# New issue orders on four engines, five denominators and three low parts by GpSimd, one warming product instead of ten

## What was changed

The order of the instructions on VectorE, ScalarE, GpSimd and TensorE is written anew. Five denominators (units 0, 1, 4, 5, 6) are added by GpSimd; their backward scan then writes on-chip SBUF in place of PSUM. The low parts of hidden pairs 1 to 3 are made by GpSimd, which reads a copy that ScalarE makes of the hidden values. The numerator of the last unit is added by VectorE. The last three key tiles come in one load, and so does the dense weight. One of the ten warming products remains. Lines of "..." leave out unchanged lines; some indentation is cut.

```diff
...
 ht_lo = sb("ht_lo", [P, PAIRS, 2 * NEAR], F32R)
+ht = g
 y_sb = eu[:, 0:CT, :].rearrange("p (t a) n -> p t (a n)", t=TT)
...
 x_in, ga_in, lb_in, router_in = (sem(n) for n in ("x_in", "ga_in", "lb_in", "router_in"))
-k_in = [sem(f"k_in{i}") for i in range(CT)]
-w0_in = [sem(f"w0_in{i}") for i in range(CT)]
+k_in = [sem(f"k_in{i}") for i in range(2)]
+w0_in = sem("w0_in")
 wa_in = [sem(f"wa_in{i}") for i in range(CT)]
...
 last_sq = sem("last_sq")
+ht_copied, pool_htlo_done = sem("ht_copied"), sem("pool_htlo_done")
+last_num_done = sem("last_num_done")
+pool_den_done = sem("pool_den_done")
...
+den_on_pool = (0, 1, 4, 5, 6)
+def two_sided_of(s):
+    return f[:, s, 0, :] if s in den_on_pool else ps[:, unit_bank[s], 0:NEAR]
 def col(t, s):
     return t[:, s:s + 1]
+def ht_of(q):
+    return ht[:, q].rearrange("p a t -> p (a t)")
...
 def _(sp):
     sp.dma_start(k_all[:, 0:HEAD + NEAR], k_d[:, 0:HEAD + NEAR]).then_inc(k_in[0], 16)
-    for ct in range(1, CT):
-        part = slice(HEAD + ct * NEAR, HEAD + (ct + 1) * NEAR)
-        sp.dma_start(k_all[:, part], k_d[:, part]).then_inc(k_in[ct], 16)
+    sp.dma_start(k_all[:, HEAD + NEAR:], k_d[:, HEAD + NEAR:]).then_inc(k_in[1], 16)
     sp.dma_start(far_k[:], far_d).then_inc(far_in, 16)
...
     sp.dma_start(ga[:], ga_d).then_inc(ga_in, 16)
-    for ct in range(CT):
-        sp.dma_start(w0[:, ct, :], w0_d[:, ct, :]).then_inc(w0_in[ct], 16)
+    sp.dma_start(w0[:], w0_d).then_inc(w0_in, 16)
     for q in range(PAIRS):
...
     def clamp(ct):
-        dve.wait_ge(k_in[ct], 16)
+        dve.wait_ge(k_in[min(ct, 1)], 16)
         V.tensor_scalar(g[:, ct, 0, :], k_sb[:, ct, :], CLAMP, None, ALU.min).then_inc(kc_done, 1)
...
     def cut(s):
         l, ct = divmod(s, CT)
-        dve.wait_ge(k_in[ct], 16)
+        dve.wait_ge(k_in[min(ct, 1)], 16)
         V.tensor_scalar(eu[:, s, :], k_sb[:, ct, :], wu[:, 1, l, ct:ct + 1], CLAMP, ALU.add, ALU.min
...
             dve.wait_ge(far_valued, s - 1)
+        if s == CT:
+            dve.wait_ge(cond0_last, 1)
+        elif s == CT + 1:
+            dve.wait_ge(ratio_done, 2)
         dve.wait_ge(log_dec_done, 1)
...
         d = col(dec, s).broadcast_to([P, NEAR])
+        if s == CT:
+            dve.wait_ge(ratio_done, 1)
+        elif s == CT + 1:
+            dve.wait_ge(x1_done, 2)
+        elif s > CT + 1:
+            dve.wait_ge(cond1_done, s - CT)
         dve.wait_ge(scaled_done, s + 1)
         dve.wait_ge(far_valued, s + 1)
-        two_sided = ps[:, unit_bank[s], 0:NEAR]
+        two_sided = two_sided_of(s)
         V.tensor_tensor_scan(two_sided[:, ::-1], d, f[:, s, 0, ::-1], far_state[:, l, 0, ct:ct + 1],
...
+    def last_numerator():
+        dve.wait_ge(euv_done, UNITS)
+        dve.wait_ge(bwd_done, 2 * UNITS)
+        num = f[:, UNITS - 1, 1, :]
+        V.tensor_tensor(num, num, euv[:, UNITS - 1, :], ALU.add).then_inc(last_num_done, 1)
     def ratio(s):
...
     def ratio(s):
         dve.wait_ge(inv_done, s + 1)
-        dve.wait_ge(num_done, s + 1)
+        if s == UNITS - 1:
+            dve.wait_ge(last_num_done, 1)
+        else:
+            dve.wait_ge(num_done, s + 1)
         V.scalar_tensor_tensor(to, inv, 1.0 / DEN_MIN, f[:, s, 1, :], ALU.min, ALU.mult).then_inc(ratio_done, 1)
...
     count_experts()
+    cut(0)
     clamp(0)
-    cut(0)
+    limit()
+    decays()
+    forward(0, 0)
+    clamp(1)
     cut(1)
-    limit()
-    clamp(1)
-    decays()
+    forward(0, 1)
     one_minus_decays()
-    forward(0, 0)
-    forward(0, 1)
+    forward(1, 0)
+    clamp(2)
+    one_minus_squares()
+    cut(2)
+    log_decays()
+    forward(1, 1)
     clamp_far(0)
-    clamp(2)
-    log_decays()
-    cut_x()
+    clamp(3)
     far_args(0)
     far_args(1)
-    one_minus_squares()
-    clamp(3)
-    forward(1, 0)
-    cut(2)
     cut(3)
+    clamp_far(1)
     far_values(0)
-    clamp_far(1)
-    forward(1, 1)
+    cut_x()
+    backward(0)
+    far_values(1)
     forward(2, 0)
     far_args(2)
-    far_values(1)
-    cut(4)
-    backward(0)
     forward(2, 1)
     far_args(3)
-    denominator(0)
     backward(1)
+    ratio(0)
+    far_values(2)
     forward(3, 0)
     forward(3, 1)
-    denominator(1)
-    far_values(2)
     far_values(3)
-    ratio(0)
-    cut(5)
     backward(2)
+    ratio(1)
+    cut(4)
     denominator(2)
     backward(3)
-    ratio(1)
+    denominator(3)
     ratio(2)
...
     condition0(2)
+    ratio(3)
     far_args(4)
-    denominator(3)
+    condition0(3)
     forward(4, 1)
+    cut(5)
+    forward(5, 0)
+    far_args(5)
+    top2(0)
     far_values(4)
-    far_args(5)
-    ratio(3)
-    forward(5, 0)
-    condition0(3)
+    weigh_lora()
     far_args(6)
     forward(5, 1)
+    backward(4)
     far_values(5)
-    top2(0)
-    weigh_lora()
     far_args(7)
-    backward(4)
-    denominator(4)
-    forward(6, 0)
     far_values(6)
     end_ffn0(0)
+    ratio(4)
     end_ffn0(1)
-    ratio(4)
     far_values(7)
     condition1(0)
+    forward(6, 0)
+    cut(6)
     backward(5)
-    denominator(5)
     forward(6, 1)
-    cut(6)
     ratio(5)
+    cut(7)
     condition1(1)
     forward(7, 0)
+    forward(7, 1)
     backward(6)
-    denominator(6)
     ratio(6)
-    forward(7, 1)
     condition1(2)
-    cut(7)
     backward(7)
     denominator(7)
+    last_numerator()
     ratio(7)
...
     top2(1)
-    for q in range(1, PAIRS):
-        hidden_lo(q)
     for n in range(NE * TT):
...
     def invert(s):
         den = ps[:, unit_bank[s], 0:NEAR]
-        act.wait_ge(den_done, s + 1)
-        A(den, den, ACT.Ln, bias=bias_c[:, 0:1]).then_inc(ln_done, 1)
+        if s in den_on_pool:
+            if s == CT:
+                act.wait_ge(ratio_done, 1)
+            elif s == CT + 1:
+                act.wait_ge(x1_done, 2)
+            elif s > CT + 1:
+                act.wait_ge(cond1_done, s - CT)
+            act.wait_ge(pool_den_done, den_on_pool.index(s) + 1)
+        else:
+            act.wait_ge(den_done, s + 1 - sum(n < s for n in den_on_pool))
+        A(den, two_sided_of(s), ACT.Ln, bias=bias_c[:, 0:1]).then_inc(ln_done, 1)
         act.wait_ge(ln_done, s + 1)
...
+    def hidden_copy(q):
+        act.wait_ge(hidden_done, q + 1)
+        if q == 1:
+            act.wait_ge(fwd_done, UNITS)
+        A(ht_of(q), ht_ps[:, q, :], ACT.Copy).then_inc(ht_copied, 1)
     def hidden_out(q):
...
     gain_setup()
-    sigmoid0(0)
+    scale(0)
     exp_bonus(1)
     far_exps(0)
+    scale(1)
+    exp_k(2)
+    far_exps(1)
     exp_bonus(2)
-    exp_k(2)
+    sigmoid0(0)
+    sigmoid0(1)
+    far_exps(2)
+    invert(0)
+    exp_k(3)
+    far_exps(3)
     exp_bonus(3)
-    far_exps(1)
-    sigmoid0(1)
-    scale(0)
-    exp_k(3)
-    weights_hi(0)
-    far_exps(2)
-    scale(1)
-    exp_bonus(4)
-    far_exps(3)
     sigmoid0(2)
-    invert(0)
     scale(2)
-    weights_hi(1)
     invert(1)
-    exp_bonus(5)
     scale(3)
     invert(2)
+    weights_hi(0)
+    invert(3)
     far_exps(4)
-    invert(3)
+    gate_exp(0)
     far_exps(5)
-    weights_hi(2)
+    exp_bonus(4)
     scale(4)
+    weights_hi(1)
     far_exps(6)
-    gate_exp(0)
-    scale(5)
-    far_exps(7)
     act.wait_ge(lora_turned, 1)
     A(lora_t[:], turn0, ACT.Copy).then_inc(lora_read, 1)
+    scale(5)
+    exp_bonus(5)
     invert(4)
+    far_exps(7)
     nc.scalar.preload_act_table_set("sigmoid_and_others")
...
     nc.scalar.preload_act_table_set("natural_log_exp_and_others")
+    exp_bonus(6)
+    residual_out(0)
     invert(5)
+    weights_hi(2)
     scale(6)
-    exp_bonus(6)
+    exp_bonus(7)
     invert(6)
-    residual_out(0)
     scale(7)
-    exp_bonus(7)
+    residual_out(1)
     invert(7)
-    residual_out(1)
+    row_norm()
+    hidden_copy(1)
+    hidden_out(0)
+    hidden_out(1)
+    gate_exp(1)
+    hidden_copy(2)
+    hidden_out(2)
+    hidden_out(3)
+    hidden_copy(3)
     weights_hi(3)
-    row_norm()
-    hidden_out(0)
-    gate_exp(1)
-    for q in range(1, PAIRS):
-        hidden_out(q)
...
+    def pool_denominator(s):
+        pool.wait_ge(eu_done, s + 1)
+        pool.wait_ge(bwd_done, 2 * s + 1)
+        den = f[:, s, 0, :]
+        G.tensor_tensor(den, den, eu[:, s, :], ALU.add).then_inc(pool_den_done, 1)
     def numerator(s):
...
                         ).then_inc(wblo_done, 1)
+    def pool_hidden_lo(q):
+        pool.wait_ge(ht_done, q + 1)
+        pool.wait_ge(ht_copied, q)
+        G.tensor_tensor(ht_lo[:, q, :], ht_of(q), ht_hi[:, q, :].bitcast(F32), ALU.subtract
+                        ).then_inc(pool_htlo_done, 1)
...
     bonus(0)
+    numerator(0)
+    pool_denominator(0)
+    bonus(1)
+    bonus(2)
     value(3)
-    bonus(1)
+    pool_denominator(1)
+    condition0(0)
+    numerator(1)
+    condition0(1)
+    numerator(2)
+    bonus(3)
+    numerator(3)
     weights_lo(0)
-    bonus(2)
-    numerator(0)
-    bonus(3)
-    numerator(1)
-    condition0(0)
+    bonus(4)
+    pool_denominator(4)
+    numerator(4)
     weights_lo(1)
-    numerator(2)
-    bonus(4)
-    condition0(1)
```

(50 more changed lines are left out.)

## The program it belongs to

```python
def cond(r, k, v, w, u, t):                 # k and v are the same tensor here
    tf = sigmoid(sum(t)); d = exp(-exp(w)) * (0.5 + 0.5*tf)
    ek = exp(min(k, 30)); ekv = ek * v
    nf, df = scan(a = a*d + ekv), scan(b = b*d + ek)      # forward in time
    nb, db = the same scans, reversed in time
    euk = exp(min(u + k, 30))
    num = nf + nb - ekv + euk*v
    den = df + db - ek + euk
    return sigmoid(r) * num / max(den, 1e-8) * (0.8 + 0.2*tf)
def ffn0(x): return x @ W.T + lora_top2(x)   # gates, 8 experts of rank 16
def ffn1(x):                                 # top-2 of softmax(x / |x| @ router)
    return sum(combine[:, e] * (x @ Wa[e] @ Wb[e]) for e in range(8))
x = x + ffn0(cond(x, k, k, w0, u0, c))
x = x + ffn1(cond(x, k, k, w1, u1, c))
```

## Where the time went without the edit

| quantity | before |
|---|---|
| profiled execution, time | 77.34 us |
| its span, slowest core | 75.1 us |
| spans of the eight cores | 72.7 to 75.1 us |
| TensorE (PE) busy | 51.7 us |
| VectorE (DVE) busy | 61.3 us |
| ScalarE (ACT) busy | 36.0 us |
| GpSimd (POOL) busy | 29.8 us |
| first hidden product of layer 1 starts | 42.4 us |
| one tile of hidden products on the chain | 3.56 us |
| last condition of layer 1 ends, VectorE | 55.2 us |
| first expert product on the chain | 60.34 us |
| one hidden copy of ScalarE (128x512) | 0.60 us |
| three low parts of VectorE together | 1.89 us |
| sums of the experts on VectorE | 62.01 to 72.63 us |

### Profiler output for the unedited kernel

How to read it: one execution, slowest core, us unless ns; L and a number is a source line. 1 busy time by engine, 2 the same in 40 slices (tenths; PEclk the granted TensorE clock), 3 DMA queues, 4 the chain that set the end, 5 groups by cost and what they waited for, 6 DMA issues and landing times.

```text
span 75.1 us, 908 instructions; the slowest of 8 cores (72.7 to 75.1 us)
## 1 busy us (share of the span) xinstructions
PE 51.7 (69%) x232; PEld 42.2 (56%) x232; DVE 61.3 (82%) x165; ACT 36.0 (48%) x80; POOL 29.8 (40%) x42
## 2 busy tenths in 40 slices
PE   0200000299970199989694999999999999999910
PEld 0200000278740186978472889899879888888700
DVE  5369359999079999999999999689177899999960
ACT  6243009970899970696159973362924830000000
POOL 4043000634299599700279033496999000000000
PEclk9999999999999975899999999999999999999999
DMA  0979999999999940000000000000000000000015
GB/s 4 206 142 246 295 373 176 303 296 360 304 293 381 362 170 31 0 0 0 4 0 0 9 0 0 0 0 0 0 4 0 0 0 0 0 0 9 0 72 207
DMA packets 3317, 7.97 MB, mean 106 GB/s; under 512 B 496, under 2 KB 1008, under 8 KB 3312
## 3 DMA queue, kind: packets, MB, share of 16 engines
q1 hardware_dynamic: 3312, 7.91, 35.1%
HBM read 7.39 MB, written 0.52 MB: 105 GB/s over the span
## 4 chain that ended last, share of the span: by engine, by line
PE 31%; DVE 24%; DMA 16%; issue 13%; SPq 7%; DVEq 2%; ACT 2%; ACTq 0%
PE ps L858 19%; DMA wb<-wb_dram 16%; DVE ps L312 4%; SPq L193 4%; DVE f L238 4%; PE ps L827 3%; DVE ps L302 3%; PE ps L891 3%; PE ps L888 2%; PE ps L887 2%; DVE ps L323 2%; SPq L188 2%; DVE eu L425 2%; DVE ps L295 2%; DVE ps L331 1%
## 5 line engine op out<-in xcount | busy, mean ns | idle before, releaser
L858 PE MATMUL ps<-w,wa 128*128 128x256 f32 x64 | 14.8, 384 | 0.0
L771 PE MATMUL ps<-warm 128*128 128x256 f32 x20 | 7.4, 555 | 10.7 <-DVE f L238 10.7
L716 POOL TENSOR_TENSOR wb_lo<-wb,wb_hi 128x512 fp32r<-128x512 f32 x8 | 10.3, 1303 | 8.1 <-DVE lora_w L382 5.7
L858 PEld LDWEIGHTS ps<-w,wa 128*128 128x128 f32 x64 | 11.9, 190 | 1.4
L771 PEld LDWEIGHTS ps<-warm 128*128 128x128 f32 x20 | 5.7, 292 | 12.1 <-DVE f L238 10.8
L425 DVE SCALAR_TENSOR_TENSOR eu<-ps,cw,eu 128x512 f32<-128x512 f32 x16 | 10.6, 741 | 0.0
L238 DVE TENSOR_TENSOR_SCAN f<-ps,g 128x256 f32<-128x256 f32 x16 | 10.5, 674 | 0.0
L793 PE MATMUL ps<-cond,w 128*128 128x256 f32 x32 | 8.7, 421 | 0.0
L312 DVE TENSOR_TENSOR_SCAN ps<-ps,far_state,f 128x256 f32<-128x256 f32 x8 | 6.0, 749 | 2.5 <-ACT f L565 2.4
L695 POOL TENSOR_TENSOR g<-g,k_all 128x256 f32<-128x256 f32 x4 | 3.0, 749 | 11.8 <-ACT g L556 11.8
L707 POOL TENSOR_TENSOR f<-f,euv 128x256 f32<-128x256 f32 x8 | 5.8, 727 | 4.2 <-DVE f L315 4.2
(11 more groups left out here) (93 smaller groups left out, 94.0 us busy)
## 6 DMA issues: line engine op xcount, KB each, us to landing
wb<-wb_dram SPq DMA_DIRECT2D x4, 512.0 KB, 13.5
wa<-wa_dram SPq DMA_DIRECT2D x4, 512.0 KB, 15.5
w<-w_dram SPq DMA_DIRECT2D x4, 256.0 KB, 8.4
far_k<-far_dram SPq DMA_DIRECT2D x1, 512.0 KB, 6.2
x_sb<-x_dram SPq DMA_DIRECT2D x1, 512.0 KB, 7.3
out_dram<-eu SPq DMA_DIRECT2D x2, 256.0 KB, 2.0
k_all<-k_dram SPq DMA_DIRECT2D x3, 128.0 KB, 3.6
ga<-ga_dram SPq DMA_DIRECT2D x1, 272.0 KB, 7.5
```

Source lines behind the costliest of these rows:

```text
L716: G.tensor_tensor(wb_lo[:, e, :], wb[:, e, :], wb_hi[:, e, :].bitcast(F32), ALU.subtract).then_inc(wblo_done, 1)
L771: MM(ps[:, bank, 0:256], warm[:, 0:P], warm[:], start=True, stop=True)
L858: mm = MM(ht_ps[:, e // 2, (e % 2) * NEAR:(e % 2 + 1) * NEAR], wa[:, k, e * RANK1:(e + 1) * RANK1], cond1[:, k, :], start=k == 0 and e % 2 ...
```

## Measured

The kernel after takes 73.88 us (median of four runs, 73.75 to 74.39); four runs of the kernel before gave 77.34 to 81.04 us. The ratio of the two is 0.95, with a 95% interval of 0.937 to 0.963: faster by about 5%. The profiled execution of after took 73.94 us, its cores 70.6 to 72.1 us.

What follows compares the result with a forecast made beforehand. VectorE was taken to set the pace up to the first hidden product at 42.4 us, then gapless TensorE, with VectorE's expert sums ending the kernel. Gains 2.4 + 2.0 + 1.2 = 5.6; 77.3 - 5.6 + 2.5 = 74.2 us, range 72.2 to 77.0.

Steps and rivals of the forecast that it cites:

- Idle time removed, 2.4 + 2.0 us: Before the first hidden product: VectorE's wait ahead of its backward scan (2.4 us) and waits for far keys and x (2.0 us) go.
- All three waits: VectorE's idle times in the first part: 2.43 us ahead of the backward scan, 1.15 for far keys, 0.81 for x.
- The entry of 2.4 us: VectorE's idle time ahead of its backward scan at 21.17 us, until ScalarE has scaled the forward scans; counted as gain.
- Denominators, 3 x 0.41 = 1.2 us: Three of the five denominators fall before the hidden products and leave VectorE, a gain of 1.2 us.
- Lost, 2.5 us, to GpSimd's slower additions and to a colder TensorE: Estimated loss from the 5.6 us gain: GpSimd takes 0.73 us where VectorE took 0.41; TensorE comes to the gates colder.
- I count nothing for the second part.: From the first hidden product on: no change, as tensor work is the same without gap and the last condition is in time.
- Two hidden copies delay the gate exponentials, which cancels the low parts taken off VectorE.: In the second part: two copies of 0.60 us delay the exponentials, about cancelling 1.89 us of low parts taken off VectorE.

## Review

### Why the prediction was right, and where it was not

The prediction said 74.2 us; measured were 73.88. The direction and the mechanism of the gain were right. The account of what is lost, and where, was not, and that the number came out is luck: the sum had a net gain of 3.1 us ahead of the first hidden product and nothing behind it; the trace has 5.2 us gained ahead of it and 2.2 us given back behind.

**Main cause of the gain.** VectorE sets the pace up to the first hidden product, and it lost time there to waits for loads, some of them at second hand. On the slowest core its second backward scan stood 2.43 us behind a scale that ScalarE could not make, because a copy of expert weights, not needed for 40 us, was ahead in its list and its load landed at 19 us. The new orders put ready work ahead of these waits. On the slowest core the second backward scan starts at 16.41 us instead of 21.17, and the first condition of layer 1 at 36.64 us instead of 41.87. Of this last difference, 5.2 us, 3.1 are idle time of VectorE (3.03 us instead of 6.14) and 0.9 the denominators; the remaining 1.2 us are mostly work that now comes later, such as a forward scan of unit 6 (0.6 us). On the eight cores that idle time was 3.8 to 6.1 us before and is 1.6 to 3.0 us after. With the orders, the merged loads and the last numerator alone, and the offloads undone and ten warming products kept, the kernel took 74.99 us against 77.23 of the kernel before on that chip, a ratio of 0.974 where the whole change has 0.950. The wait for the weights alone, taken out of the kernel before by moving its copy, was worth 1.1 us (0.4 to 1.8). The merged key load is no part of the gain: with the keys in pieces again the kernel took 73.44 us, against 73.88. The new orders and the merged dense weight were not measured apart.

**Idle time removed, 2.4 + 2.0 us.** All three waits are gone in the trace, as the prediction said, but it left out what the merged key load costs: a new wait of 1.47 us on the slowest core. So VectorE's idle time ahead of the first condition of layer 1 fell by 3.1 us there, not 4.4, and loading the keys in pieces takes the new wait away. The entry of 2.4 us also held for the slowest core alone; the other seven waited 0.25 to 1.46 us there.

**Denominators, 3 x 0.41 = 1.2 us.** Nearly right: with the five back on VectorE the kernel took 74.67 us, 0.8 us more, and the trace puts 0.92 us ahead of the first hidden product. The row's duration of 0.41 us overlaps the next instruction; VectorE's pitch for one is 0.32 us.

**Lost, 2.5 us, to GpSimd's slower additions and to a colder TensorE.** This allowance failed for the first part: neither of the two losses it names showed there. It came out in the sum because 2.2 us were lost in the second part. GpSimd's additions cost no more waiting than they freed. The colder TensorE cost nothing, and here the sign was wrong: its pace is slow at first after the idle stretch (8 dense products in 2.85 us on the slowest core, later 12 in 2.75 us), yet VectorE does not wait for the gates there. With ten warming products instead, the granted clock on three cores fell to 0.50 in the gate stage and VectorE waited 0.5 to 0.95 us for the gates; that version reached the first hidden product 1.0 us later behind its first backward scan than the one with one warming product (26.76 against 25.74 us, both with the denominators on VectorE), and its time is about 0.5 us above what its other parts add up to. The number of warming products was not changed alone.

**"I count nothing for the second part."** This step failed: it became 2.2 us longer. VectorE reached its first condition of layer 1 earlier partly by putting work behind it, forward scans of units 6 and 7 and clamps, so the next two conditions came later after it. TensorE, which had worked without a gap, now waited 0.45 and 0.56 us for them. Of this stage's 1.25 us, 1.0 is one collision. GpSimd began a 1.27 us low part of the weights 0.02 us before VectorE's clamp of keys, and the clamp took 1.40 us instead of 0.34. With that GpSimd work moved to a later idle stretch, the stage took 17.35 us instead of 18.37, which shows the cause. The Trainium skill, SBUF — State Buffer, section Who interferes with whom, says that a tensor_scalar in a two-port mode and a GpSimd instruction exclude each other for the whole of the one that began first. This trace agrees: the clamp reads and writes SBUF, and ends 0.15 us behind the first of the two GpSimd operations; its mode stands in no row.

**"Two hidden copies delay the gate exponentials, which cancels the low parts taken off VectorE."** This does not cancel; it costs 0.9 us net. The first high part stands behind the first copy, which waits until TensorE has finished the second pair of hidden values, so VectorE waited 2.21 us for that high part, 0.87 us when the copies were left out. The gate exponentials came another 0.24 us later. GpSimd's low part then held one tiny VectorE operation for 0.84 us and another for 0.27 us. Together that is 2.7 us against the 1.80 us of low parts saved. With copies and low parts on GpSimd undone, the sums began 2.02 instead of 2.92 us behind the first expert product.

**Why times moved less than traces.** The last three versions (low parts back, GpSimd's work later, keys in pieces) gained 0.9, 1.0 and 0.7 us on the way they touch and 0.1, 0.3 and 0.4 us in the median. The span of the slowest core, as the median of four executions each, fell by 0.5, 0.7 and 0.5 us from the 72.0 us of after. The time is that of the slowest core plus 1.8 to 2.8 us around it in the profiled executions, and with GpSimd's work moved, a core whose granted clock fell to 0.50 in the first hidden tile took the 1.0 us back; beyond this the difference stays open.

### What to carry to other kernels

- Look in an in-order engine for work with a late input that stands ahead of work others need. The idle time then appears on another engine, with the innocent one in between as releaser; follow it back to the load.
- When work goes to GpSimd, look at what VectorE does in the same microseconds. Put long GpSimd operations where VectorE is idle or reads PSUM (the sums of the experts, which read PSUM, took 10.63 us with GpSimd busy beside them for the first 4.9 us, and 10.62 us in the kernel before, without it); a duration far above that of its group's median is the sign.
- Pulling the first result of a stage forward by moving other work behind it can starve the consumer one tile later. Lay both engines' pitches side by side over the whole stage.

### What the runs showed of the hardware that was not expected

- A VectorE operation of 128x2 elements took 1.00 us beside a GpSimd operation that had begun, 0.16 us without. The delay appears as its duration, not as idle time.
- More warming products, lower clock later. With ten and the new orders, the granted clock fell to 0.50 (1.2 GHz) for a stretch on all eight cores, on five of them between 18 and 24 us and on three between 24 and 30 us, after the warming burst and a few gate and dense products; in the kernel before it did so on three cores. With one warming product it stayed at 1.00 (2.4 GHz) on all cores of after up to the first hidden tile. That tile still ran largely at 0.50 on two of these eight cores: 5.39 us instead of 3.70.
- Products ran slowly although the granted clock showed 1.00: in after, 8 dense products took 2.85 us from 20.8 us on, soon after 8.4 us of idle time, and 12 of them took 2.75 us from 27.0 us on, both at 1.00. The granted clock alone does not give the pace.
